# Order of SyncE's transfers in a fused embedding, cross-network and tower kernel, and the queue of one weight load

### What is the reference?

```python
for W in (f0, f1, f2):                 # (39*39,128), (128*39,128), (128*39,128)
    z = jnp.einsum('bfd,bgd->bfgd', x0, xk).reshape(b, f * g, d)
    xk = jnp.einsum('bpd,pm->bmd', z, W)
    outs.append(xk)
z = jnp.sum(jnp.concatenate(outs, axis=1), axis=-1)
h = jnp.maximum(jnp.concatenate([z, dense_ctx], 1) @ W_top1 + b_top1, 0.0)
h = jnp.maximum(h @ W_top2 + b_top2, 0.0)
y = h @ W_top3
```

### What does the change do?

SyncE's order for each group becomes: the first x0r transfer of the group before, store, shifted copies, stack of the group before, next 36 rows, and then x0r transfers 1, 2 and 3. The load of W2 moves from SyncE's queue, after the fourth group's side rows, to ScalarE's queue, right after the first group's base copies and once W1's low part is made.

```diff
             def side_rows(t, g, left):
 
-                x0r_slots(t, g, (0, 1, 2))
                 stack_group(t, g)
                 if left:
                     rest_group(*((t, g + 1) if g + 1 < GROUPS else (t + 1, 0)))
-                x0r_slots(t, g, (3,))
+                x0r_slots(t, g, (1, 2, 3))
 
             def body(t, first, left):
                 for g in range(GROUPS):
+                    if g:
+                        if not first or g > 1:
+                            x0r_slots(t, g - 1, (0,))
+                    elif not first:
+                        x0r_slots(t - 1, GROUPS - 1, (0,))
                     if not first:
                         sp.wait_ge(*x0r_ready(t - 1, g))
                     store_group(t, g)
@@
                     elif not first:
                         side_rows(t - 1, GROUPS - 1, True)
-                    if first and g == 3:
-
-                        sp.wait_ge(w1_low, UNITS)
-                        sp.dma_start(W2[:], w2).then_inc(w1_in, 16)
 
             tiles(sp, body)
+            x0r_slots(TILES - 1, GROUPS - 1, (0,))
             side_rows(TILES - 1, GROUPS - 1, False)
@@
             for i in range(len(BLOCKS)):
                 base_dma(act, 0, i, first_base_in)
+            act.wait_ge(w1_low, UNITS)
+            act.dma_start(W2[:], w2).then_inc(w1_in, 16)
             copy_x0r()
             high_x1(0, 0)
```

### What did one profiled run look like?

The page is one execution under the profiler, slowest core; times in us unless marked ns, Lnnn a source line. Parts: engine busy times, 40 slices in busy tenths (PEclk is TensorE's granted clock), DMA queues, the critical chain, the costliest instruction groups (busy, mean ns, idle before and its releaser), DMA issues. The chain is left out here.

```text
span 1299.3 us, 21328 instructions
## 1 busy us (share of the span) xinstructions
PE 1239.6 (95%) x5562; PEld 976.1 (75%) x5562; DVE 1013.6 (78%) x770; ACT 1008.9 (78%) x3636; POOL 918.0 (71%) x962
## 2 busy tenths in 40 slices
PE   6958799999999999999999999999999999999998
PEld 6646577877778777877778777877778777877777
DVE  2556788788877888788887898688887888678991
ACT  1547688788877898788887888788887888779951
POOL 7787867687786877777876877778876877752200
PEclk9979999999999999999999999999999999999999
DMA  6646655555555555545555555555555554653100
GB/s 188 140 37 97 114 73 79 79 58 53 65 78 75 73 79 78 60 41 74 76 74 74 79 78 67 43 65 77 75 73 78 78 71 37 72 70 8 40 17 1
DMA packets 798855, 90.63 MB, mean 70 GB/s; under 512 B 770536, under 2 KB 777192, under 8 KB 798528
## 3 DMA queue, kind: packets, MB, share of 16 engines
q1 hardware_dynamic: 788366, 87.05, 49.4%
q0 software_dynamic: 10240, 2.58, 1.6%
q10 hardware_dynamic: 178, 0.26, 0.1%
HBM read 76.55 MB, written 8.72 MB: 66 GB/s over the span
## 5 line engine op out<-in xcount | busy, mean ns | idle before, releaser
L609 ACT ACTIVATE scaled<-ring,x0r 128x128 f32<-128x128 f32 x3456 | 959.8, 439 | 217.9 <-PE ring L899 208.1
L766 DVE TENSOR_REDUCE x<-scaled 128x64 f32<-128x2560 f32 x256 | 718.8, 2808 | 0.1
L895 PE MATMUL ring<-W1h,x1h 128*128 128x512 f32 (+1 forms) x1280 | 571.1, 446 | 11.1 <-DVE scaled L749 9.5
L899 PE MATMUL ring<-W1h,x1l 128*128 128x512 f32 (+1 forms) x1280 | 496.5, 388 | 0.0
L896 PE MATMUL ring<-W1l,x1h 128*128 128x512 f32 (+1 forms) x1280 | 495.9, 387 | 0.0
L749 DVE TENSOR_TENSOR scaled<-ring,x0r 128x512 f32<-128x512 f32 x384 | 263.0, 685 | 228.4 <-PE ring L899 223.6
L453 POOL DMA_INDIRECT emb<-in_tables,idx x320 | 308.3, 963 | 80.2 <-issue 75.9
L895 PEld LDWEIGHTS ring<-W1h,x1h 128*128 128x128 f32 x1280 | 242.5, 189 | 96.2 <-DVE scaled L749 26.1
L465 POOL TENSOR_TENSOR moved<-moved 128x512 f32<-128x512 f32 (+1 forms) x217 | 280.8, 1295 | 9.8 <-DMA moved<-rows 8.3
L896 PEld LDWEIGHTS ring<-W1l,x1h 128*128 128x128 f32 x1280 | 242.5, 189 | 59.6 <-issue 20.6
L899 PEld LDWEIGHTS ring<-W1h,x1l 128*128 128x128 f32 x1280 | 241.2, 188 | 50.4 <-DVE x1l L729 0.4
(11 more groups left out here) (78 smaller groups left out, 426.9 us busy)
## 6 DMA issues: line engine op xcount, KB each, us to landing
moved<-rows SPq DMA_DIRECT2D x96, 512.0 KB, 4.7
moved<-rows SPq DMA_DIRECT2D x93, 78.0 KB
rows<-emb SPq DMA_DIRECT2D x96, 72.0 KB, 2.9
emb<-in_tables,idx POOLq DMA_INDIRECT x320
W<-in_w SPq DMA_DIRECT2D x2, 2496.0 KB, 12.6
moved<-rows SPq DMA_DIRECT2D x64, 40.0 KB
x0r<-rows SPq DMA_DIRECT2D x124, 19.5 KB
pairs_h<-pairs_h SPq DMA_DIRECT2D x31, 72.0 KB
```

The source lines that it names most:

```text
L609: last = nc.scalar.activation(scaled[:, i % 2, pair, :, j2], ring[u % RING][:, (f - a) * CROSS:(f - a + 1) * CROSS], ACT.Copy, scale=x0r[: ...
L766: nc.vector.tensor_reduce(x2[:, i % X2_RING, cols], scaled[:, i % 2, :, cols, :].rearrange("p q m j -> p m q j"), AX.XY, ALU.add).then_inc ...
L895: nc.tensor.matmul(dst, x1h[:, g % 2, c], W1h[:, w], start=True, stop=False)
L899: nc.tensor.matmul(dst, x1l[:, g % 2, c], W1h[:, w], start=False, stop=True).then_inc(unit_made, 1)
```

### How fast was the old version?

| | us |
|---|---|
| time, median of 3 runs (lowest to highest) | 1303.31 (1302.48 to 1304.42) |
| the profiled execution's own time | 1301.11 |
| its span in the profile | 1299.3 |
| TensorE matmul busy in the span | 1239.6 (95%) |
| VectorE, ScalarE, GpSimd busy | 1013.6, 1008.9, 918.0 |
| SyncE's hardware queue, share of 16 engines | 49.4% |

### Faster or slower?

Run time went down by 1.5%.

| | before | after |
|---|---|---|
| median us (lowest to highest, 4 runs each) | 1302.89 (1300.68 to 1304.42) | 1281.92 (1280.15 to 1290.96) |
| profiled execution's own time, span | 1301.11, 1299.3 | 1283.41, 1281.6 |

The ratio is 0.9849, 95% interval 0.9824 to 0.9874: about 20 us less (the two medians lie 21.0 us apart).

What follows compares the result with a forecast made beforehand. The prediction took TensorE to set the pace from about 210 us, with waits for stacked rows before. Savings of about 24 us, less 4 to 6 us for W2's early load, made net 18 us: 1285 us, range 1275 to 1298.

Steps and rivals of the forecast that it cites:

- What bounds the kernel: TensorE sets the pace from about 210 us; before, its whole-chunk matmul waits 25.6 us for stacked rows behind x0r transfers.
- Group 0: In group 0, stacked copies leave at about 64.3 us, land near 71, saving 6 to 7 us of TensorE's 13.7 us wait.
- The second wait (3.9 us): TensorE's second wait for the stacked rows, between 50 and 210 us, would lose about 1 us of its 3.9.
- a rival: x0r pushed past SyncE's 6.6 us slack: VectorE, ScalarE wait at group starts, 31 groups at about 1 us, 1316 us; slower 0.08.
- The wait of 7 us near 160 us: TensorE's wait near 160 us, behind W2's load in SyncE's queue, would lose about 7 us.
- W2's load beside the first shift, 4 to 6 us: W2's 2.5 MB, sent at about 26 us beside the first shift, would start the first group 4 to 6 us later.
- The later groups, 6.5 us: After 210 us, TensorE's 6.5 us of waits for the stacked rows would nearly all go.
- The clock: With less standing still, TensorE's stretches at half clock would give back some 3 us.
- The two terms of the load: W2's move: about 7 us saved near 160 us, against a first group starting 4 to 6 us later.

### Why was the prediction right in its sum and wrong in some of its terms?

The main cause of the 20 us is the place of the two copies that stack the short chunk's rows (`stack_group`) in SyncE's queue. With only these put ahead of the three x0r transfers of the same group, and all else as before, the kernel took 1283.7 us for 1303.4 of the kernel before; with the whole new order but W2's load left in SyncE's queue 1282.7; with W2's load alone moved 1298.9, beside 1301.9 for the kernel before in the same runs. The forecast was 1285 us, 18 us less, in the range 1275 to 1298; measured were 1281.9.

Point by point. A group's time runs from the start of ScalarE's copy of its first-layer result to that copy in the next group, each read from one profiled execution; groups count from 0. The start of group 0 alone differs by up to 2.4 us between kernels that are the same up to there.

- **What bounds the kernel.** That TensorE sets the pace later on, and that the first groups wait for transfers, held: from 210 to 1180 us it is busy for 958.5 us before and 962.5 after, while its wait for the stacked rows between 50 and 210 us fell from 25.6 to 2.7 us.
- **Group 0: near the number by luck.** The forecast was that the copies would land near 71 us, held up by store and shifted copies behind x0r's first transfer, and save 6 to 7 us. The matmul on the stacked rows ran at 72.13 us for 77.70, after a wait of 2.70 us for 13.67, and the group took 8.5 us less. But what held the copies up was not x0r's first transfer. SyncE had all before them issued at 64.2 us and stood until 68.4 for GpSimd, which had both parts of the rows at 69.7 us for 64.3 before. W2's early load made it late: with the new order but the load left in SyncE's queue, GpSimd had them at 64.1, the matmul ran at 66.5, and there too SyncE stood for GpSimd, from 58.3 to 62.8 us.
- **The second wait (3.9 us), of which the sum saved 1. This step failed.** The wait vanished, but group 1 did not get faster: it took 44.2 us for 41.8, since TensorE stood for 5.14 us where ScalarE waited for `x0r`. This price of the order is missing in the sum. The prediction had only reckoned with it as a rival, in all groups; it came in the first ones, and from 210 to 1180 us the trace lists no wait of ScalarE or VectorE for `x0r`. How far back x0r stands sets its size: with x0r's first transfer behind the copies too, that wait was 12.06 us and the kernel took 1287.4.
- **The wait of 7 us near 160 us, put down to W2's load.** Two things were needed for it, the load and the copies' place, and taking away either was enough: with only the load moved the wait was gone, and with only the two copies moved it was gone too (with the whole new order and the load left in place 2.85 us of it stayed). Group 2 took 35.3 us with only the load moved and 34.8 with only the copies moved, for 43.9 before. But then group 3 gave some of it back, with 38.8 and 41.1 us for 35.7. Over groups 2 and 3 together the load's move was worth 5.6 us in the old order and 5.0 in the new one, so the 7 us were too much.
- **W2's load beside the first shift, 4 to 6 us.** About right, though it came by another way than the one forecast. The first group was ready 2.4 us later, but by the start of group 2 the load had cost 5.0 us in the old order and 7.0 in the new one. It took 12.9 us from issue to landing. VectorE's last product of the first group started at 40.9 us, after a wait of 4.94; before, all seven were done by 35.8. And GpSimd got the second group's shifted rows at 52.1 us for 46.7. So the load's move wins and loses about the same: 3 us in all when it was moved alone, and on top of the new order no difference that the runs can tell (1281.9 us with it, 1282.7 without). Without any load of W2 the changed kernel took 1278.5 us.
- **The later groups, 6.5 us.** The waits went, and the groups from 3 to 31 won 4.9 us.
- **The clock.** In the 10 us from 70 to 80 the granted clock was 0.50 before, the lower level of 1.2 GHz, after TensorE had stood since 64.0; after, it was 0.77 and 0.88. But the new wait in group 1 brings a stretch at 0.50 of its own, from 95 to 100 us, so the 3 us of the sum are not shown as a gain of their own.

That the sum came within about 3 us is in part luck. The order's terms (6 to 7, 1 and 6.5 us of waiting, 3 for the clock) came to about 17 us, and it measured 19.3 with the load left in SyncE's queue; within it group 0 won 10.1 us for the 6 to 7 of the forecast, which made up for the missing price in group 1. The two terms of the load came to about 2 us and measured 3 alone, with both its gain and the way of its cost off.

The Trainium skill's page "DMA: Bandwidth & Descriptors", section "Queues, rings and completion order", says that SyncE and ScalarE each have a ring on the same 16 engines, that an engine consumes a ring in its order, and that it takes turns between rings. The runs agree with both halves. Copies behind x0r land late and copies ahead of it don't: TensorE waited 13.67 us before and 2.11 with that swap alone. And W2's load on ScalarE's queue still slowed the transfers of the others: VectorE got the last of the first group's rows, which SyncE's queue brings, after a wait of 4.94 us, and SyncE could store the second group's rows only at 37.6 us, when GpSimd's gathers had landed, for 33.5 us with the load left in SyncE's queue. So GpSimd started on the shifted rows at 52.1 us instead of 46.4.

### What carries over to other kernels?

In a queue that serves several consumers, put the small transfer with the earliest deadline ahead of the slow ones, and look at the slow ones' queue time, not at their bytes. A large load that seems to cause a wait may need an order without slack to do so, and on another queue it costs elsewhere: move it alone, and follow the groups ahead of the wait and behind it before the wait is booked as a gain. And whatever is moved back in the queue needs its own deadline checked, in the first groups above all, where nothing has been fetched ahead.

### What did the runs show of the hardware?

A transfer of `x0r` moves 19.5 KB in packets of one number, and before the change issuing three of them held SyncE for 13.5 us. While they ran the DMA engines were busy for only 0.54 and 0.55 of the time, at 4 and 10 GB/s, and still what stood behind them waited. In the trace after, a stretch with large transfers reached a share of 1.00 at 336 GB/s (first line); one with hardly anything but x0r stayed at 0.56 and 9 GB/s (second):

```profile
105.00:110.00 5.00, 5.00 (x21) 3.69 (x21) 4.21 (x4) 3.67 (x14) 3.76 (x4) 1.00 1.00 336
```

```profile
80.00:85.00 5.00, 5.00 (x25) 4.20 (x24) 5.00 (x4) 5.00 (x22) 4.54 (x5) 1.00 0.56 9
```

So a DMA share near one half is no sign of a queue with room in it.
